# Cross-attention heads: context products as 64x64 quarters, and the tensor engine's rounds written out

## The edit

Each context product is cut in two along its 128 weight columns. The two halves of the columns write the two halves of the bank's partitions, and with the two row halves there are four products of 64x64 where there were two of 64x128; the moving operand of both column halves is the same. The tensor engine's loop over rounds 1 to 6 becomes straight code; the loops of the other engines stay.

```diff
+def heads_written_out(enter, body):
+
+    enter()
+    for r in range(HEAD_ROUNDS):
+        body(r, r == 0, r < HEAD_ROUNDS - 1)
...
             for b in range(2):
                 for o in range(2):
                     half = slice(o * S, (o + 1) * S)
-                    last = pe.matmul(m.ps[1 - u][:, o, j * P + b * S:j * P + (b + 1) * S],
-                                     m.v[j // 2][half, 2 * (j % 2) + b, u, :], m.pT[u][half, j, b * S:(b + 1) * S],
-                                     start=True, stop=True)
+                    for d in range(HD2 // S):
+                        cols = slice(d * S, (d + 1) * S)
+                        last = pe.matmul(m.ps[1 - u][cols, o, j * P + b * S:j * P + (b + 1) * S],
+                                         m.v[j // 2][half, 2 * (j % 2) + b, u, cols],
+                                         m.pT[u][half, j, b * S:(b + 1) * S], start=True, stop=True)
         last.then_inc(*hd.main.pe.did("ctx", u))
...
-    heads_rounds(pe, enter, body)
+    heads_written_out(enter, body)
```

## The program it belongs to

```python
def _cross_attention(q_in, kv_in, wq, bq, wk, bk, wv, bv, wo, bo, bias_k, bias_v):
    b, q_len, _ = q_in.shape
    t = kv_in.shape[1]
    qh = (q_in @ wq + bq).reshape(b, q_len, H, K)          # H = 16, K = 128
    kh = (kv_in @ wk + bk).reshape(b, t, H, K)
    vh = (kv_in @ wv + bv).reshape(b, t, H, K)
    kh = jnp.concatenate([kh, jnp.broadcast_to(bias_k, (b, 1, H, K))], axis=1)
    vh = jnp.concatenate([vh, jnp.broadcast_to(bias_v, (b, 1, H, K))], axis=1)
    logits = jnp.einsum('bqhk,bthk->bhqt', qh, kh) / scale
    weights = jax.nn.softmax(logits, axis=-1)
    ctx = jnp.einsum('bhqt,bthk->bqhk', weights, vh).reshape(b, q_len, H * K)
    return ctx @ wo + bo
```

## Where the time went without the edit

| | before |
|---|---|
| Device time, 3 runs | median 987.27 us (984.85 to 987.67) |
| Span of the profiled execution | 982.8 us |
| PE busy | 944.6 us (96%), 8321 records |
| PEld busy | 795.7 us (81%) |
| DVE, ACT, POOL busy | 592.1 us (60%), 462.5 us (47%), 411.8 us (42%) |
| PE's share of the chain that ended last | 74% |
| Context products (L1351), PE busy | 64.1 us, 6% of the chain |
| Instruction queues of the DMA | 67 packets, 0.92 MB |

### Profiler output for the unedited kernel

One profiled execution on the slowest core, in us unless ns is written; L12 is line 12 of the kernel. 1 busy time (PEld: TensorE's weight loads), 2 busy tenths in 40 slices (PEclk: granted clock), 3 DMA queues, 4 the chain that ended last, 5 costly groups with the idle time before them and its releaser, 6 DMA issues.

```text
span 982.8 us, 21494 instructions
## 1 busy us (share of the span) xinstructions
PE 944.6 (96%) x8321; PEld 795.7 (81%) x8321; DVE 592.1 (60%) x974; ACT 462.5 (47%) x1026; POOL 411.8 (42%) x572
## 2 busy tenths in 40 slices
PE   6999999989999999999999999999999999999998
PEld 4777777966788888988897888998888888678776
DVE  5899986767544433344356433344426766999883
ACT  4677874237643333333334333333342434576565
POOL 2143346875365333333246343342422862344231
PEclk9999999999999999999999999999999999999999
DMA  9100000310011110111101110111100100000000
GB/s 298 37 23 2 2 2 22 116 54 2 1 55 50 54 50 25 37 54 48 54 7 55 50 54 21 42 49 48 54 22 18 41 14 1 1 2 6 13 6 23
DMA packets 24147, 37.15 MB, mean 38 GB/s; under 512 B 4432, under 2 KB 16528, under 8 KB 23824
## 3 DMA queue, kind: packets, MB, share of 16 engines
q1 hardware_dynamic: 24080, 36.23, 11.9%
HBM read 35.17 MB, written 1.05 MB: 37 GB/s over the span
## 4 chain that ended last, share of the span: by engine, by line
PE 74%; DVE 12%; ACT 5%; issue 4%; POOL 4%; DMA 0%; DVEq 0%; ACTq 0%; POOLq 0%
PE ps L1292 18%; PE ps L790 13%; PE ps L1309 9%; PE ps L1351 6%; PE ps L1948 5%; PE ps L890 4%; PE ps L1327 4%; PE ps L1337 2%; DVE sb L2476 2%; DVE sb L656 1%; PE ps L270 1%; DVE sb L650 1%; PE ps L2026 1%; PE ps L421 1%; PE ps L2112 1%
## 5 line engine op out<-in xcount | busy, mean ns | idle before, releaser
L837 POOL TENSOR_TENSOR sb<-sb 128x256 fp32r<-128x256 f32 (+1 forms) x128 | 102.5, 801 | 278.0 <-DMA sb<-in_heads_a 144.9
L1292 PE MATMUL ps<-sb 128*128 128x512 f32 x768 | 187.7, 396 | 1.0 <-issue 1.0
L1292 PEld LDWEIGHTS ps<-sb 128*128 128x128 f32 x768 | 139.5, 188 | 33.0 <-ACT sb L1425 3.1
L790 PE MATMUL ps<-sb 128*128 128x256 f32 x1152 | 148.4, 286 | 0.0
L790 PEld LDWEIGHTS ps<-sb 128*128 128x128 f32 x1152 | 141.4, 191 | 2.1 <-issue 0.2
L839 POOL TENSOR_TENSOR sb<-sb 128x256 fp32r<-128x256 f32 (+1 forms) x128 | 115.8, 905 | 10.0
L1522 DVE SCALAR_TENSOR_TENSOR sb<-ps,sb 128x512 fp32r<-128x512 f32 x64 | 45.1, 747 | 95.6 <-ACT sb L1458 95.5
L1309 PE MATMUL ps<-sb 128*128 128x256 f32 x768 | 99.2, 285 | 0.4 <-DVE sb L1490 0.4
L1502 DVE TENSOR_REDUCE sb<-ps 128x8 f32<-128x520 f32 x32 | 22.4, 700 | 126.6 <-PE ps L1327 126.6
L1309 PEld LDWEIGHTS ps<-sb 128*128 128x128 f32 x768 | 95.0, 191 | 3.0 <-issue 0.9
L1425 ACT ACTIVATE sb<-ps,sb 128x512 f32<-128x512 f32 x64 | 43.8, 685 | 107.9 <-PE ps L1292 107.8
(11 more groups left out here) (221 smaller groups left out, 1668.2 us busy)
## 6 DMA issues: line engine op xcount, KB each, us to landing
sb<-in_heads_a SPq DMA_DIRECT2D x32, 386.0 KB, 3.0
sb<-in_heads_c SPq DMA_DIRECT2D x16, 256.0 KB, 3.6
sb<-in_heads_b SPq DMA_DIRECT2D x32, 128.0 KB, 3.1
sb<-in_mlp_a SPq DMA_DIRECT2D x16, 128.5 KB, 2.1
sb<-in_mlp_b SPq DMA_DIRECT2D x16, 128.0 KB, 2.1
sb<-in_w_r SPq DMA_DIRECT2D x1, 2048.0 KB, 7.5
sb<-in_encT SPq DMA_DIRECT2D x1, 1024.0 KB, 6.2
sb<-in_ctx SPq DMA_DIRECT2D x1, 1024.0 KB, 8.1
```

The lines of the kernel that those rows point to most:

```text
L790: last = pe.matmul(m.acc(t), lhsT[x], rhs[w], start=opens and n == 0, stop=False, skip_group_check=True)
L837: pool.tensor_tensor(high, src, one, ALU.mult).then_inc(*G.did(name + "_high", u))
L1292: last = pe.matmul(m.ps[u][:, c, :], m.w_parts[u][w][:, (KD * q + k) * P:(KD * q + k + 1) * P], rows[x][:, k, c * 512:(c + 1) * 512], star ...
```

## Timing with the edit

The edit saved 2.4% of the run time.

The changed kernel takes 962.26 us (960.65 to 963.25, 4 runs) against 987.18 us before (4 runs): ratio 0.976, with a 95% interval of 0.9743 to 0.9777.

The account below looks back on a forecast made before the run. The tensor engine was taken as the bound in the head attentions. 987.3 us plus 6 to 7 for the context products, with next to nothing for straight code, gave 993.5 us, range 974 to 1001 us.

Parts of the forecast that it names:

- Where the bound lay: Head attentions: tensor engine busy for all of a 49 us stretch, chain through it alone, so context changes reach the end in full.
- That the weight columns set the 62.6 ns: Context products before: 62.6 ns a record was read as the load of 128 weight columns.
- The floor of 35 ns a record: Context products after: 64-column records cost about 35 ns by load or issue; 2048 take 70 to 74 us, 6 to 10 more.
- Two row halves did not escape that load before: Context products: two row halves had not escaped the 128-column load, so four quarters were not expected to escape about 35 ns.
- The rival that came true: Context quarters overlap, loads included: 17 ns by moving columns; at 27 ns, 9 us less, 978 us; faster by over 0.3%: 0.34.
- The written-out rounds: Tensor engine's loop as straight code: next to nothing, no hole across the jump to recover; fetching could add a little.

## Looking back

### Why the prediction was wrong

**The main cause of the outcome.** Before, a context record had the tensor engine load 128 columns of weights for only 64 moving columns, and the weight columns set its time: with half of the moving columns left out, the line went only from 64.1 to 63.2 us, and with half of the weight columns left out (the changed kernel with one column half only) it took 37.2 us. The change halves the weight columns of each product, and the products of all four quarters of the array overlap, loads included, when they take the quarters in turn. So the second column half comes almost free. The line fell from 64.1 to 37.6 us, 26.5 us less, and the kernel by 25 us.

**Where the bound lay: right.** The prediction said that the tensor engine is busy without a gap in the heads and that the chain goes through it alone, so that what the context gains or loses reaches the end. Of 26.5 us on the line, 24.9 us reached the measured time (22.2 us in the pair of profiled executions, where the tensor engine's idle time grew by 3.8 us). 2.0 us of that idle time is a new wait for probabilities from the vector engine; it does not come from the shorter context, since the written-out rounds alone, with the old products, show 1.8 us of it.

**That the weight columns set the 62.6 ns: right, and now shown; its size was not that of one load.** With one part of the array at a time a record took 104 ns at 128 weight columns and 52 ns at 64, with the same 64 moving columns, so the price follows the weight columns. TensorE: Matmul & The Clock Gate, a page of the Trainium skill, says in its section on LDWEIGHTS that a load takes the number of columns over 1.2 ns, whatever the rows; an estimate from it is 107 ns for 128 and 53 ns for 64. The trace agrees, with 104 and 52.

**The floor of 35 ns a record: the step that failed.** The prediction took the 36.0 ns of the scores and the 35.2 ns of the small heads' context (64 weight columns, 65 or 34 moving columns) for the price of any record with 64 weight columns, and multiplied it by 2048, for 70 to 74 us, 6 to 10 us more than before (its sum then took only 6 to 7 of them). But both of those lines alternate between two column halves of the array. Their 35 ns is not a floor of the record but a cycle of about 70 ns shared by two parts. With four parts in turn the set still took 68 to 74 ns, and a record 17 to 18.4 ns, so neither the load nor the issue of a record is a floor of 35 ns. Two runs show it from both sides: with only one column half computed, two parts in turn, half as many records took 37.2 us (36.3 ns each); and with the same 2048 records ordered so that one quarter worked eight products long, they took 108.8 us (53.1 ns each) and the kernel 1029.1 us. The second pair of quarters therefore cost 0.4 us, where the prediction charged it some 35 us. Why parts in turn share a cycle of 68 to 74 ns, when one quarter by itself needs only 52 to 53 ns, stays open.

**"Two row halves did not escape that load before": also wrong.** The prediction took 62.6 ns as one load after another. When the order of the old products kept each row half for eight products, a record took 104 ns. So 62.6 ns already was half of a pair whose members overlap: 125 ns a pair, where two of them one after the other take 208 ns. Parts of the array were working side by side, loads included, in the kernel before. TensorEngine Tiling (Array Packing), another page of the Trainium skill, states in its key properties that different tiles can load weights and multiply in parallel; these runs agree, though not wholly: two row halves gain a factor of 104/62.6 = 1.7, four quarters 53.1/18.4 = 2.9.

**The rival that came true.** The way to the other side was named, quarters overlapping with their loads, and so was its full size: 17 ns a record, read from the small heads' scores, the only line before that used four quarters (68 ns a record at 256 moving columns). The text then discounted it to 27 ns and 978 us. The row with the same partition of the array was the better guide than the rows with the same number of columns. Taken whole it gives 2048 x 17 = 35 us, 29 us less, and 958 us, close to the 962.3 us measured. Part of that closeness is luck. The 17 ns was worked out by moving columns alone, a quarter of 68 ns; but two parts in turn shared a cycle of 70 ns with only 34 moving columns as well, so the moving columns did not set that cycle, and a quarter of 70 ns is 17.5 ns by another way. No run varied the moving columns of the four quarters.

**The written-out rounds: right.** The prediction gave them next to nothing, because the work across the loop's jump showed no hole. Alone they took 986.3 us against 985.3 us, ratio 1.0005 (0.999 to 1.0021), although the instruction queues moved 1.28 MB where they had moved 0.92.

### What to carry to other kernels

When a short product runs on a part of the array, divide its busy time by its records and then multiply by the number of parts that take turns: that is the cycle of one part, and here it was this which the finer partition kept (at 64 weight columns 73 ns with two parts, 74 ns with four), not the price of a record. Where leaving out half of the moving columns hardly changes a product's price, it is worth trying to cut the weight columns in halves and to alternate the parts: here it paid even though the number of products doubled. The order counts as much as the cut: the same 64x64 products, one quarter at a time, made this kernel slower than the uncut ones had been, 1029.1 against 987.2 us.

### What the hardware did that was not expected

Four quarters in turn sustain a record every 17 ns (64 in 1.09 us), each with a weight load of its own in the trace; a plain fp32 product is two such records, so 34 ns.

A long stretch on one row half can be followed by a lower clock. In the kernel before, with the row halves apart (64x128 products, one half for eight products), the granted clock was 0.97 over the execution and 0.63 in the 4 us after one context stage, a mean between the two levels of 1.2 and 2.4 GHz, though the tensor engine was busy throughout; the 24 output products there took 4.16 us instead of 2.87. It did not happen after every such stage: in the round before, the same 24 products took 2.87 us. Busy time by stretch in that kernel, the granted clock third from the end:

```profile
478.00:484.00 6.00, 6.00 (x47) 5.44 (x43) 4.77 (x8) 0.64 (x1) 2.33 (x2) 1.00 0.28 80
488.00:492.00 4.00, 4.00 (x24) 4.00 (x24) 1.41 (x2) 1.19 (x3) 0.00 (x0) 0.63 0.00 0
492.00:500.00 8.00, 8.00 (x66) 7.54 (x65) 1.41 (x2) 1.27 (x2) 5.74 (x9) 1.00 0.06 16
```

With the quarters in a row the stage was as long, 3.33 us on one quarter after another, and the clock stayed at 1.0 over the execution. Both are single runs, and why one lost the clock and the other kept it stays open.
